# Attention loop of a token selection, attention and spline kernel: order of scores, turning, maximum and exponential

**Trace summary.** How to read it: one execution, slowest core, us unless ns; L and a number is a source line. 1 busy time by engine, 2 the same in 40 slices (tenths; PEclk the granted TensorE clock), 3 DMA queues, 4 the chain that set the end, 5 groups by cost and what they waited for, 6 DMA issues and landing times. The chain is left out here.

```text
span 2807.9 us, 50441 instructions
## 1 busy us (share of the span) xinstructions
PE 2243.8 (80%) x18416; PEld 1674.9 (60%) x18416; DVE 2178.8 (78%) x3187; ACT 1685.1 (60%) x3182; POOL 351.3 (13%) x462
## 2 busy tenths in 40 slices
PE   0213297987879797887979949999999999999997
PEld 0213276776767676776768725665665665666665
DVE  6983377776767677776766566999999999999998
ACT  4232266575756666675755455677677667767763
POOL 1324112111212012111210000000010010010000
PEclk9555679697977888796885569999999999999998
DMA  4443625436272625435272130000000000000000
GB/s 126 121 141 89 113 77 125 105 88 129 72 138 86 134 77 120 112 91 124 71 131 77 30 120 1 5 14 9 4 13 8 4 13 8 4 13 8 3 7 13
DMA packets 216610, 184.31 MB, mean 66 GB/s; under 512 B 19781, under 2 KB 212246, under 8 KB 215206
## 3 DMA queue, kind: packets, MB, share of 16 engines
q1 hardware_dynamic: 210289, 176.79, 26.1%
q0 software_dynamic: 4608, 4.66, 0.6%
q10 hardware_dynamic: 1525, 0.31, 0.1%
HBM read 105.74 MB, written 75.93 MB: 65 GB/s over the span
## 5 line engine op out<-in xcount | busy, mean ns | idle before, releaser
L1358 PE MATMUL L<-W2S,E 128*128 128x384 f16 x2112 | 540.9, 334 | 59.2 <-DVE E L1444 42.1
L806 ACT ACTIVATE PTH<-S 105x384 f16<-105x384 f32 (+1 forms) x960 | 333.5, 387 | 385.4 <-PE S L640 380.5
L1360 PE MATMUL L<-W2S,E 128*128 128x192 f16 x2112 | 527.2, 251 | 0.0
L640 PE MATMUL S<-ident,P 128*105 128x128 f32 (+1 forms) x2400 | 445.9, 322 | 77.2 <-ACT P L789 75.5
L836 DVE TENSOR_REDUCE nmax<-S 128x1 f32<-128x525 f32 (+1 forms) x480 | 333.9, 696 | 203.1 <-PE S L628 175.1
L814 DVE SCALAR_TENSOR_TENSOR PTL<-S,PTH 105x640 f16<-105x640 f32 (+1 forms) x480 | 335.5, 699 | 163.7 <-ACT PTH L806 157.7
L640 PEld LDWEIGHTS S<-ident,P 128*105 128x105 f32 (+1 forms) x2400 | 352.8, 209 | 116.6 <-ACT P L789 62.1
L789 ACT ACTIVATE P<-S,nmax 128x525 f32<-128x525 f32 (+1 forms) x480 | 333.7, 695 | 42.3 <-DVE nmax L836 38.4
L1337 PE MATMUL L<-E,W1S 128*128 128x384 f16 x1056 | 346.2, 328 | 13.7 <-DVE E L1444 12.7
L1338 PE MATMUL L<-E,W1S 128*128 128x384 f16 x1056 | 345.9, 328 | 0.0
L1339 PE MATMUL L<-E,W1S 128*128 128x384 f16 x1056 | 345.9, 328 | 0.0
(11 more groups left out here) (200 smaller groups left out, 3756.9 us busy)
## 6 DMA issues: line engine op xcount, KB each, us to landing
skew_dram<-U SPq DMA_DIRECT2D x96, 400.0 KB, 4.5
Z<-skew_dram SPq DMA_DIRECT2D x96, 400.0 KB, 3.4
QKS<-parts_dram SPq DMA_DIRECT2D x288, 98.4 KB, 4.9
parts_dram<-XP SPq DMA_DIRECT2D x24, 590.6 KB, 7.4
ST<-in_L_ffn_w_dram SPq DMA_DIRECT2D x4, 1536.0 KB, 19.1
ST<-in_L_ffn_w_dram SPq DMA_DIRECT2D x2, 3072.0 KB, 17.5
w_dram<-W2S SPq DMA_DIRECT2D x2, 3072.0 KB, 14.2
W2S<-w_dram SPq DMA_DIRECT2D x2, 3072.0 KB, 13.6
```

The source lines that it names most:

```text
L640: last = nc.tensor.transpose(S[0:KB, col:col + m], P[0:m, n % 2, KB * j:KB * (j + 1)], ident[0:m, 0:m])
L806: ins = nc.scalar.activation(turned_tile(PTH, n, m, j0, j1), turned_tile(S, n, m, j0, j1), ACT.Copy, scale=PSCALE)
L1358: nc.tensor.matmul(L2[:, o:o + 2 * D], E[:, m % 2, 0, k, t], w, start=(m == 0 and k == 0), stop=False)
L1360: last = nc.tensor.matmul(L2[:, o + D:o + 2 * D], E[:, m % 2, 1, k, t], W2S[:, :, m * CP + k, 0, :], start=False, stop=last_k)
```

**Old kernel.**

- Time, median of 3 runs: 2803.98 us (2782.89 to 2817.99)
- The profiled execution's own time: 2809.65 us
- Its span: 2807.9 us
- TensorE busy, share of the span: 2243.8 us, 80%
- VectorE: 2178.8 us, 78%
- ScalarE: 1685.1 us, 60%
- GpSimd: 351.3 us, 13%
- Mean granted TensorE clock: 0.848 of full speed

**Task.**

```python
# x (8, 750, 192) float32; D 192, 12 heads of 16, spline layers 192 -> 512 -> 192 with 16 control points
# selection: scores = layernorm(x) * gamma + beta, dotted with w; the 525 best of 750 rows, by falling score
h = x_kept                                             # (8, 525, 192)
# attention on layernorm(h)
qkv = x @ qkv_w.T + qkv_b                              # 12 heads of 16
attn_scores = einsum('bhtd,bhsd->bhts', q, k)          # 525 x 525 for each batch and head
rel_pos = clip(s - t, -16, 16) + 16
rel_scores = einsum('bhtd,tsd->bhts', q, rel_pos_emb[rel_pos])
attn = softmax((attn_scores + rel_scores) * scale)
h = h + (einsum('bhts,bhsd->bhtd', attn, v)) @ out_w.T + out_b
h = h + kan_layer(kan_layer(layernorm(h), w1), w2)     # cubic B-splines
```

**Change tried.** On TensorE, step n used to write the scores of step n, turn step n-1 and weigh step n-2. It now turns step n-1, writes the scores of step n+1, then weighs step n-2. On ScalarE the exponential of step n now stands ahead of the high copies of step n-1. On VectorE the maximum taken at the head of turn n is that of step n+1; the low part of step n-1 stays at the end of the turn. The first scores and the first maximum of a batch are taken at its turn 0. The waits inside the functions are the same: the scores of a step still wait for the low part three steps before it.

```diff
--- before.py
+++ after.py
@@ -1075,10 +1075,10 @@
 
             def turn(b, more):
                 for n in range(STEPS + 1):
+                    if n < STEPS:
+                        act_exp(act, b, n)
                     if n >= 1:
                         split_high(act, b, n - 1)
-                    if n < STEPS:
-                        act_exp(act, b, n)
                     for kind, k, base, of in jobs_of(b, more):
                         if JOB_STEP[kind, k] == n and kind not in "VO":
                             read_job(act, kind, k, base, of)
@@ -1113,10 +1113,12 @@
 
             def turn(b, more):
                 for n in range(STEPS + 2):
-                    if n < STEPS:
-                        pe_score(pe, b, n)
+                    if n == 0:
+                        pe_score(pe, b, 0)
                     if 1 <= n <= STEPS:
                         pe_turn(pe, b, n - 1)
+                    if n + 1 < STEPS:
+                        pe_score(pe, b, n + 1)
                     for kind, k, base, of in jobs_of(b, more):
                         if JOB_STEP[kind, k] == n:
                             if (kind, k) == ("A", 0):
@@ -1162,8 +1164,10 @@
 
             def turn(b, more):
                 for n in range(STEPS + 2):
-                    if n < STEPS:
-                        dve_max(dve, b, n)
+                    if n == 0:
+                        dve_max(dve, b, 0)
+                    if n + 1 < STEPS:
+                        dve_max(dve, b, n + 1)
                     if n >= NT + 2 and (n - 3) % NT == NT - 1:
                         dve_norm(dve, b, (n - 3) // NT)
                     if n in (4, 6, 8, 11):
```

**Predicted.** VectorE's work in series with writing and handovers was to bound the loop: 892 + 394 + 120 and some 90 us make about 1495 for 1280, 215 us more. Forecast: 3010 us, 2920 to 3090 in 8 of 10 cases.

**After the run.** The edit cost 12.1% of the run time.

The changed kernel takes 3125.55 us (3116.22 to 3145.63, 5 runs), against 2792.77 us for the kernel before in 5 runs. The ratio is 1.1205, with a 95% interval of 1.1164 to 1.1245. The profiled execution took 3145.63 us, with a span of 3143.9 us and a mean granted clock of 0.783. Its span is 336.0 us longer than that of before.

A forecast was written before the change was run, and what follows sets the result against it.

The forecast's parts named there:

- two things together: Attention loop: scores of n+1 wait for low part n-2, and VectorE's order leaves it idle meanwhile; slower by over 2%: 0.91.
- The circle of exponential, turning and copies: Through ScalarE and TensorE: sets the full-clock step, exponentials 2.27 us apart; taking the high copies out helps only there.
- The way to a faster kernel: Copies were the real price, VectorE's waits stay hidden, some 290 full-clock steps save 0.3 us each: 2715 us; chance 0.04.
- VectorE's own work in series: Attention loop: everything VectorE does, heads' sums and next batch's splits too, is in series with writing and handovers: 892 us.
- the writing at 0.82 us a step: TensorE's writing of scores, VectorE idle meanwhile: 480 steps of 0.82 us, 394 us, for short last tiles and mixed clocks.
- the handovers on both sides: Before and after the writing, and between VectorE instructions: 0.25 us a step, 120 us in all.
- up to 80 us for a lower one: Less dense TensorE work may keep the clock at half for longer, so writing costs up to another 80 us.
- start and drain of the batches: Part of the attention loop that stays beside the series of VectorE's work, writing and handovers: some 90 us.

**Why the prediction named the right side and the wrong size.**

**The main cause.** The change put the writing of the scores in series with all of VectorE's work. The writing for step n+1 needs the low part of step n-2, because S has three slots; VectorE takes the maximum of n+1 right behind that low part and before the low part of n-1; so from each low part to the next maximum VectorE has nothing to do. The idle time before the maximum grew from 203.1 to 700.7 us, that before the low part fell from 163.7 to 9.2 us, and the loop grew by 336 us. With the low part taken from a buffer outside S, so that this dependency alone is gone, the kernel took 2878.32 us (ratio 1.0327 instead of 1.1205), and the mean granted clock in the loop, 0.68 in the changed kernel, was back at 0.79; the same edit in the kernel before gave 1.0063. A writing without its band of relative scores saved 176 us in the changed kernel and nothing in the kernel before (ratio 1.0044). Part of that difference is the clock, which fell in the kernel before; at one level of the clock a step became 0.31 us (full) and 0.53 us (half) shorter in the changed kernel, and 0.14 and 0.03 us in the kernel before.

**Which part of the change did it: as forecast.** The prediction blamed two things together: the writing needs a low part one step nearer, and VectorE's order leaves it nothing else to do. With TensorE's new order alone the kernel took 2802.57 us (1.0021); with VectorE's maximum one step ahead added to that it took 3160.67 us (1.1297); with the exponential ahead of the copies as well, the whole change, it is 1.1205. VectorE's new order without TensorE's was not run.

**The circle of exponential, turning and copies: right that it does not pay for the loss.** The prediction said that the copies come out of a circle that set the full clock step. TensorE's wait for exponentials fell from 75.5 to 15.1 us, but it fell to 27.4 us with the exponential left behind the copies too, so most of that fall is not due to the exponential's new place. That place is worth some 35 us in the changed kernel (3160.67 against 3125.55 us); what it is worth without the new dependency was not isolated. The way to a faster kernel, 2715 us, needed VectorE's waits to stay hidden, and they did not.

**VectorE's own work in series: the term was right.** It was put at 892 us and is 884.

**The step that failed: the waits around that work.** The prediction put the writing at 0.82 us a step and the handovers on both sides, with those between VectorE's instructions, at 0.25, together 1.07 us. Over 455 steps (all but the first three of each batch and the very last) the traces show 0.26 us from the low part to the writing, 1.00 us of writing and 0.04 us to the maximum, together 1.30 us. That is 0.23 us x 480 = 110 us more, without any gap between VectorE's own instructions. Two things were under-sized, and a third point shows where the lower clock acts:

- The writing was put too short even for the old mix of levels, by 0.07 us a step or some 30 us in all. In the changed kernel it takes 0.78 us at full clock and 1.15 us at half clock; at the mix of levels of before (317 steps of 455 at full clock, 138 at half) that is 0.89 us, and the kernel before has 0.87. The prediction started from one full tile (0.68 and 1.17 us) and lowered it for the last tile of a head, which has 13 rows. In the changed kernel's trace the last tile is not the cheap one at full clock: it takes 0.77 us at full and 1.01 us at half clock, and the fourth tile, which like it is written in two pieces, takes 0.88 and 1.34 us; the first takes 0.69 and 1.18 us.
- The clock fell. The prediction kept the mix of levels of before, mean 0.80, and granted up to 80 us for a lower one as an aside; it became 0.68. Steps whose writing began at half clock went from 138 to 267 of 455. At the old mix the three waits would add up to 1.13 us (0.20, 0.89 and 0.04), with the handovers as forecast, and they are 1.30 us. The whole step says the same: at the old mix the steps of the changed kernel would be 317/455 x 2.90 + 138/455 x 3.52 = 3.09 us, and they are 3.26 us, before 2.49. So of 0.77 us added to a step, 0.60 us stands at a given level and 0.17 us, about 80 us in all, goes with the lower clock. That share is worked out from the trace and was not isolated.
- The low part isn't always the last thing that the writing waits for. Half of the writings start within 0.06 us of it, but the mean is 0.26 us (0.14 at full and 0.34 at half clock), since TensorE's list has weighing, at some steps a job, and the turning ahead of it. In one step the low part ended at 890.57 us, while TensorE was in a job of 1.67 us; weighing and a turning of 1.40 us came next, the writing began at 892.17 us, and VectorE had idled for 2.90 us:

```profile
888.95 1.67 PE L592 MATMUL spare<-EB,qf 96*128 96x198 f32 x4
...
889.76 0.81 DVE L814 SCALAR_TENSOR_TENSOR PTL<-S,PTH 105x640 f16<-105x640 f32 x1
...
890.98 1.40 PE L640 MATMUL S<-ident,P 128*105 128x128 f32 x5
...
892.17 0.63 PE L622 MATMUL S<-QKS 96*128 96x512 bf16 x1
...
893.47 0.70 DVE L836 TENSOR_REDUCE nmax<-S 128x1 f32<-128x525 f32 x1 [2.90 <-PE S L624]
```

The prediction also put 90 us for start and drain of the batches, with no row behind it; by the same sum (1616 less 884 less 480 x 1.30) the trace leaves 108 us. So 206 us were forecast (2804 to 3010; the terms themselves add up to 215) and 333 us measured (2793 to 3126), outside the range.

**What stays open.** With the dependency gone the changed kernel is still 3.3% above the kernel before, about 90 us. The trace points at the weighing, which waits 146 us for VectorE's head sums and low parts there, before 46 us: the head sum now stands behind a maximum that waits, 425.6 us in all there, before 203.1 us. No run took that part alone. A fourth slot for S was not tried. The Trainium skill, page "PSUM — Partial Sum Buffer", section "PSUM bank collisions raise a hardware error", asks that two engines be kept apart by bank and quadrant of PSUM and not by address. No run here shows such a collision.

**What to carry to other kernels.**

When a step is moved ahead, list for each engine what it may still do while it waits. Here a dependency with one step of lead less cost 0.2% while VectorE had one piece of work in hand. With the maximum ahead, and nothing in hand, the kernel lost 13%; in the whole change, which lost 12%, taking the dependency away gave back 8.8 points of it. And size a writing that newly lies in series by every shape that it has, and not at the clock of before alone: here the clock in the loop fell from 0.80 to 0.68 with the waiting, and was back at 0.79 without the dependency.

**What the runs showed of the hardware that was not expected.**

In the kernel before, less work for TensorE lowered its clock and gave nothing back. Without the band of relative scores that kernel had a mean clock of 0.68 in the loop (with it, 0.80), one product of the turning took 361 ns (322), and the whole kernel took 2810.29 us for 2795.30 us. A step was no longer at either level, 2.24 us for 2.38 at full clock and 2.70 us for 2.73 at half clock, but 253 of 455 steps ran at half clock, before 138. The Trainium skill, page "TensorE: Matmul & The Clock Gate", section "Part 1: The HAM clock gate", says that a monitor sets the clock by how busy TensorE has been, and that the two states to be seen are 1.2 and 2.4 GHz. The traces agree on the levels, since stretches stand at 0.50 or 1.00 and others mix the two. Busy time alone doesn't tell which one: in the changed kernel TensorE was busy for 7.36 of 8 us at 0.50 (1056 to 1064 us) and for 7.39 of 8 us at 1.00 (1040 to 1048 us). Busy time is itself longer at the lower clock for the same work: the writing of the scores took 1.15 us at half clock and 0.78 us at full clock in the changed kernel.
